# A recommender with history attention: users grouped by a rank over all partitions, user and item rows read as tokens

**Profiler page.** The page is one execution under the profiler, slowest core; times in us unless marked ns, Lnnn a source line. Parts: engine busy times, 40 slices in busy tenths (PEclk is TensorE's granted clock), DMA queues, the critical chain, the costliest instruction groups (busy, mean ns, idle before and its releaser), DMA issues.

```text
span 1176.6 us, 15863 instructions
## 1 busy us (share of the span) xinstructions
PE 738.9 (63%) x2654; PEld 407.5 (35%) x2655; DVE 634.9 (54%) x1929; ACT 398.8 (34%) x838; POOL 873.3 (74%) x902
## 2 busy tenths in 40 slices
PE   1556566676665665766657567666666677757665
PEld 1243333334332332433324333333333343424343
DVE  7705446456464554645556464646465665646443
ACT  0213333333332333333333333333343333333333
POOL 7777777777777777777777777777777777777770
PEclk9758888888788788887788888888787887777787
DMA  7661141111111111121111111111111111111210
GB/s 113 56 27 27 26 27 26 26 27 25 27 26 26 26 26 26 27 26 27 26 27 26 26 26 26 26 26 27 26 26 26 27 25 27 26 26 26 27 26 5
DMA packets 55774, 33.70 MB, mean 29 GB/s; under 512 B 40035, under 2 KB 40983, under 8 KB 55767
## 3 DMA queue, kind: packets, MB, share of 16 engines
q0 software_dynamic: 28800, 30.40, 17.2%
q1 hardware_dynamic: 22048, 2.47, 1.6%
q10 hardware_dynamic: 4919, 0.76, 0.5%
HBM read 33.08 MB, written 0.01 MB: 28 GB/s over the span
## 4 chain that ended last, share of the span: by engine, by line
POOL 62%; issue 28%; POOLq 6%; DVE 1%; PE 1%; DMA 1%; ACT 0%; DVEq 0%; ACTq 0%; SPq 0%
POOL hist_in L352 58%; POOLq L395 5%; POOL x_all L352 2%; POOL hist_ids L352 1%; POOLq L397 1%; DMA hist_in<-in_hist_W,idx 1%; DVE scratch L835 0%; POOLq L387 0%; DVE row_count L836 0%; POOLq L391 0%; DMA hist_nat<-in_history 0%; POOLq L402 0%; PE psT L675 0%; POOLq L75 0%; POOLq L392 0%
## 5 line engine op out<-in xcount | busy, mean ns | idle before, releaser
L352 POOL DMA_INDIRECT hist_in<-in_hist_W,idx x844 | 816.9, 968 | 257.1 <-issue 255.6
L675 PE MATMUL psT<-ident,hist_pe 128*128 128x128 f32 x452 | 103.1, 369 | 297.9 <-ACT hist_pe L534 297.8
L1031 DVE TENSOR_TENSOR pT<-psT,itemT 128x512 f32<-128x512 f32 x113 | 78.1, 692 | 251.3 <-ACT hT L563 210.9
L675 PEld LDWEIGHTS psT<-ident,hist_pe 128*128 128x128 f32 x452 | 64.8, 180 | 347.9 <-ACT hist_pe L534 333.8
L746 PE MATMUL psL<-itemT,w_item 128*128 (+1 forms) x226 | 185.0, 915 | 0.0
L534 ACT ACTIVATE hist_pe<-hist_in 128x512 f32 (+1 forms) x113 | 71.0, 628 | 298.2 <-SPq L334 298.0
L752 PE MATMUL psL<-hT,w_hist 128*128 128x512 f32 x226 | 154.4, 771 | 0.0
L1045 DVE TENSOR_REDUCE rows_x<-prod 128x585 f32 x113 | 135.4, 1198 | 17.9 <-DVE prod L1040 15.5
L1040 DVE TENSOR_TENSOR prod<-rows_x,e 128x585 f32<-128x585 f32 x113 | 87.2, 772 | 90.8 <-ACT e L570 54.3
L776 PEld LDWEIGHTS psS<-w,h 128*128 128x128 f32 x448 | 101.5, 278 | 96.4 <-issue 96.4
L762 PE MATMUL psL<-h,w 128*64 128x256 f32 x448 | 73.1, 405 | 91.1 <-ACT h L553 91.1
(11 more groups left out here) (198 smaller groups left out, 763.7 us busy)
## 6 DMA issues: line engine op xcount, KB each, us to landing
hist_in<-in_hist_W,idx POOLq DMA_INDIRECT x844, 2.4
idx<-rows_all SPq DMA_DIRECT2D x116, 4.0 KB
hist_nat<-in_history SPq DMA_DIRECT2D x4, 400.0 KB, 4.6
hist_ids<-in_history,hist_row POOLq DMA_INDIRECT x16, 3.6
x_all<-in_item_W,row_ids POOLq DMA_INDIRECT x16, 5.3
x_all<-in_user_W,row_ids POOLq DMA_INDIRECT x16, 5.4
dense_nat<-in_user_dense SPq DMA_DIRECT2D x1, 200.0 KB, 6.2
mw<-in_mW ACTq DMA_DIRECT2D x1, 128.0 KB
```

What stands on the lines that cost most here:

```text
L352: return pool.indirect_dma_start(out=dst, out_offset=None, in_=table, in_offset=bass.IndirectOffsetOnAxis(ap=ids, axis=0))
L675: ins = pe.transpose(psT[:, q * P:(q + 1) * P], hist_pe[:, q * P:(q + 1) * P], ident[:, :])
L1031: dve.tensor_tensor(pT[:, :].rearrange("p (q n) -> p q n", q=PAIRS), psT[:, :].rearrange("p (q n) -> p q n", q=PAIRS), item, ALU.mult).the ...
```

**Starting point.**

| | before |
|---|---|
| median of 3 runs | 1177.46 us (1176.17 to 1179.83) |
| span of the profiled execution | 1176.6 us |
| chain that ended last | POOL 62%, issue 28%, POOLq 6% |
| busy: POOL, PE, DVE, ACT | 873.3, 738.9, 634.9, 398.8 us |
| share of software DMA queue | 17.2% of 16 engines, 28,800 packets, 30.40 MB |
| mean granted TensorE clock | 0.816 of full speed |

**Task.**

```python
u_emb = user_W[user_id]          # 25000 x 64; ids drawn from 78 to 199964
i_emb = item_W[item_id]          # 62500 x 64; ids drawn from 202 to 499889
c_emb = cat_W[item_category]     # 1000 x 16
d_emb = dur_W[item_dur_bkt]      # 20 x 8
hist = hist_W[history_seq]       # 62501 x 64; 2048 x 200 ids
t = i_emb[:, None, :]
tb = jnp.broadcast_to(t, hist.shape)
feat = jnp.concatenate([hist, tb, hist * t, hist - t], axis=-1)
h = jax.nn.relu(feat @ aW0 + ab0)            # 256 -> 64
h = jax.nn.relu(h @ aW1 + ab1)               # 64 -> 32
scores = (h @ aW2 + ab2)[..., 0]
scores = jnp.where(history_seq == 0, -1e9, scores)
w = jax.nn.softmax(scores, axis=-1)
pooled = jnp.einsum('bl,bld->bd', w, hist)
x = jnp.concatenate([u_emb, i_emb, c_emb, d_emb, user_dense, item_dense, pooled], axis=-1)
h = jax.nn.relu(x @ mW0 + mb0)               # 244 -> 256
h = jax.nn.relu(h @ mW1 + mb1)               # 256 -> 128
return jax.nn.sigmoid((h @ mW2 + mb2)[..., 0])
```

**Change tried.** The host lays out user, item and history tables as one table, and puts constants, weights and dense features into a few packed arrays. A user's own user row and item row become two more tokens of its list (unless they are the last row of their table, which is a constant); since their keys sort first, they land in slots 0 and 1 of the group's first chunk, and VectorE extracts them from there. Group 0 is user 0 of every partition, unranked: its keys are made directly from the loaded ids, and 32 gathers are issued before any rank or plan is there. The other 1,920 users are ranked over all partitions: ScalarE makes signs of each token count against every possible count, TensorE sums them over the partitions with matrices of ones and of a triangle, and VectorE picks each user's rank. In each group's first chunk, 45 one-hot bf16 matmuls move the ids (in two bf16 parts) and the side features (in three) of the next group's 128 users into place. The 48 setup gathers are gone. The last-row score and the transposed item embedding are now worked out for each group in the chunks instead of once at the start, and the logits are returned to the users' natural order by a one-hot matmul for each group. The index load of a chunk is issued when the chunk three before it has landed, instead of four.

```diff
 # GpSimd
-            for g in range(EARLY):
-                history(g)
-            pool.wait_ge(ids_ready, 1)
-            for g in range(G):
-                rows(a["item_W"], row_ids[:, 1, g:g + 1], x_all[:, g + 1, X_ITEM:X_ITEM + D]).then_inc(emb_gathered, 16)
-            for g in range(EARLY, G):
-                history(g)
-            for g in range(G):
-                rows(a["user_W"], row_ids[:, 0, g:g + 1], x_all[:, g + 1, X_USER:X_USER + D]).then_inc(side_gathered, 16)
+            for p in range(DEPTH):
+                pool.wait_ge(sorted_, p + 1)
+                for j in range(SLOTS):
+                    slot_row(p, j)
             pool.wait_ge(plan_ready, 1)
             pool.wait_ge(slots_ready, 2)
...
-            with pool.Fori(0, pool.snap((total + (DEPTH - 1)) // DEPTH)) as i:
+            with pool.Fori(0, pool.snap((total + (DEPTH - 1)) // DEPTH - 1)) as i:
                 for p in range(DEPTH):
+                    used = pool.value_load(slots_of[0:1, bass.ds(i * DEPTH + (DEPTH + p), 1)], min_val=1, max_val=SLOTS)
                     pool.wait_ge(idx_loaded[p], (i + 1) * 16)
-                    pool.wait_ge(copied, i * (2 * DEPTH) + (2 * p + 2))
+                    pool.wait_ge(copied, i * (2 * DEPTH) + (2 * DEPTH + 2 * p + 2))
...
 # ScalarE
+            act.wait_ge(pool_zeroed, 1)
             act.wait_ge(zeroed, 1)
+            act.wait_ge(parts_ready, 1)
...
             act.wait_ge(landed, 1)
             copy_hist(0)
+            act.wait_ge(ui_ready, 1)
             copy_rows(0, 0)
...
 # TensorE, ranks over all partitions
+            for k in range(1, 4):
+                part = range((k - 1) * PART, k * PART)
+                pe.wait_ge(levels_ready, k)
+                for g in part:
+                    pe.matmul(psX[0:G, 0:W + 1], half_w[:, 0:G], same[:, g, :], start=(g == 0), stop=False)
+                    pe.matmul(psV[:, 0:W + 1], tri[:, :], same[:, g, :], start=(g == 0), stop=False)
+                pe.wait_ge(above_ready, k)
+                for g in part:
+                    ins = pe.matmul(psX[0:G, 0:W + 1], half_w[:, 0:G], above[:, g, :], start=False, stop=(g == G1 - 1))
...
+            def permute(g):
+                pe.wait_ge(pick_ready, g + 1)
+                pe.wait_ge(moved_ready, g + 1)
+                for k in range(G1):
+                    pe.matmul(psV[:, 0:VW], pick[:, k, :], v1[:, k, :], start=(k == 0), stop=False,
+                              skip_group_check=True)
+                    pe.matmul(psV[:, 0:VW], pick[:, k, :], v2[:, k, :], start=False, stop=False,
+                              skip_group_check=True)
+                    ins = pe.matmul(psV[:, L:VW], pick[:, k, :], v3[:, k, :], start=False, stop=(k == G1 - 1),
+                                    skip_group_check=True)
+                ins.then_inc(perm_done, 1)
...
                 add_hist(t + 1)
+                if kind == 0:
+                    permute(g)
+                if kind == 1:
+                    layer0(g)
+                if kind == 2:
+                    layer1(g)
+                    logit(g)
+                    look_up(g)
+                    to_natural(g)
...
 # VectorE
+            dve.wait_ge(hist_loaded[0], 16)
+            chain(dve.tensor_scalar(key_row[:, :], hist_nat[:, 0, :], float(LAST), -float(NH), ALU.min, ALU.max))
+            chain(dve.tensor_copy(moved[:, 0:L], key_row[:, :]))
+            prepare(0, moved[:, 0:L], 0.0, 0)
+            dve.wait_ge(pool_zeroed, 1)
+            count_last(0, 0)
...
+            sort_step(0, idx[0][:, :])
+            sort_step(1, idx[1][:, :])
...
+            sort_step(2, idx[2][:, :])
...
+            sort_step(3, idx[3][:, :])
...
+            pick_group()
...
+            dve.sem_inc(parts_ready, 1)
...
+                go_on(t5, half5, dve.compute_val(dve.snap((t5 + 1) % 2)))
+                dve.wait_ge(landed, t5 + 2)
+                extract(g + 1, dve.compute_val(dve.snap((t5 + 1) % DEPTH)))
+                softmax(t5, last_chunk)
+                dve.wait_ge(item_kept, g + 2)
+                times_item(g + 1, t5 + 1)
```

More of the change, by code:

```diff
@@ L35, with attention_columns, mlp_columns, const_columns @@
 PAD_KEY = 0.25
+SIDE_HEAD = 2
+SIDE_TAIL = 4
+def attention_columns(D, H1, H2):
+    at, cols = 0, {}
+    for name, n in (("hist", 2 * D), ("diff", 2 * D), ("prod", 2 * D), ("item", 2 * H1), ("w1", 2 * H2), ("w2", 4),
+                    ("b0", 1), ("b1", 1), ("b2", 1), ("diff_lo", H1), ("last_col", 1), ("last_row", D + 1),
+                    ("last_user", D), ("last_item", D)):
+        cols[name] = (at, at + n)
+        at += n
+    return cols, at
+def mlp_columns(M0, M1, NV, CD):
+    at, cols = 0, {}
+    for name, n in (("mw0", 2 * M0), ("mw_cd", M0), ("mw1", 2 * M1), ("mw2", 1), ("mb0", 2), ("mb1", 1), ("mb2", 1),
+                    ("tab", (NV + 1) * CD)):
+        cols[name] = (at, at + n)
+        at += n
+    return cols, at
+def const_columns(W, G1, NV):
+    at, cols = 0, {}
+    for name, n in (("ident", P), ("iota", P), ("levels", W + 1), ("earlier", G1 * G1), ("vocab", NV + 1),
+                    ("lane", 1), ("below", 1), ("top", 1), ("span", 1)):
+        cols[name] = (at, at + n)
+        at += n
+    return cols, at
 def build(nc, a, out):
     B, L = a["history"].shape
-    LAST = a["hist_W"].shape[0] - 1
-    D = a["hist_W"].shape[1]
+    D = a["table"].shape[1]
+    NU, NI = a["sizes"][0], a["sizes"][1]
+    NC_, ND = a["sizes"][2], a["sizes"][3]
+    NH = a["table"].shape[0] - NU - NI
+    LAST = NH - 1
     G = B // P
-    MAXC = L // SLOTS
+    G1 = G - 1
+    W = L + SIDE_HEAD
+    MAXC = -(-W // SLOTS)
+    SPAN = MAXC * SLOTS
     T = G * MAXC + DEPTH
-    LAST_KEY = -(LAST + 1.0)
+    BASE = NU + NI
+    LAST_KEY = -(BASE + LAST + 1.0)
     DUMMY = 2
     NK = (G * MAXC + MAXC) * SLOTS
[L50 to L62, removed]
+    DC, DD = a["sizes"][4], a["sizes"][5]
+    H1, H2 = a["sizes"][6], a["sizes"][7]
+    FD = a["sizes"][8]
+    M0, M1 = a["sizes"][9], a["sizes"][10]
+    SW = SIDE_HEAD + FD + SIDE_TAIL
+    S_CAT, S_DUR, S_P, S_G = (SIDE_HEAD + FD + k for k in range(SIDE_TAIL))
+    XB = FD + D
     NV = -(-NC_ // P)
@@ new lines, in build, with of @@
+        mw = sb("mw", [P, MWID])
+        plan_c = sb("plan_c", [G, 2 * G + 2 + T])
+        def of(tile, cols, name, rows=slice(0, P)):
+            return tile[rows, cols[name][0]:cols[name][1]]
+        ident = of(cst, ccols, "ident")
+        iota = of(cst, ccols, "iota")
+        levels = of(cst, ccols, "levels")
+        earlier = of(cst, ccols, "earlier")
+        vocab0 = ccols["vocab"][0]
+        lane = of(cst, ccols, "lane")
+        c_below = of(cst, ccols, "below")
+        c_top = of(cst, ccols, "top")
@@ new lines, in build @@
+        c_span = of(cst, ccols, "span")
+        scan = plan_c[:, 0:2 * G + 1]
+        limit = plan_c[:, 2 * G + 1:2 * G + 2]
+        starts = plan_c[:, 2 * G + 2:2 * G + 2 + T]
+        w_hist, w_diff, w_prod, w_item = (of(aw, acols, k) for k in ("hist", "diff", "prod", "item"))
+        w1, w2 = of(aw, acols, "w1"), of(aw, acols, "w2")
+        b0, b1, b2 = of(aw, acols, "b0"), of(aw, acols, "b1"), of(aw, acols, "b2")
+        lo_rows = slice(0, D)
+        w_diff_lo, last_col = of(aw, acols, "diff_lo", lo_rows), of(aw, acols, "last_col", lo_rows)
@@ new lines, in build @@
+        tie_n = sb("tie_n", [P, G1])
+        rank0 = sb("rank0", [P, G1])
+        rank = sb("rank", [P, G1])
+        pick = sb("pick", [P, G1, P], BF16)
+        moved = sb("moved", [P, W])
+        side_all = sb("side_all", [P, G + 2, SW])
+        reach = sb("reach", [G, W])
+        max_col = sb("max_col", [G, 1])
+        top0 = sb("top0", [1, 1])
+        chunks_i = sb("chunks_i", [G, 1], I32)
+        chunks_i2 = sb("chunks_i2", [G, 1], I32)
+        chunks_f = sb("chunks_f", [G, 1])
+        plan = sb("plan", [1, 96], I32)
@@ L98, in build @@
         slots_of = sb("slots_of", [1, T], I32)
[L99 to L131, removed]
+        key = sb("key", [P, W])
         key_wrap = sb("key_wrap", [P, L])
         key_row = sb("key_row", [P, L])
+        pad_row = sb("pad_row", [P, L])
         top8 = sb("top8", [P, SLOTS])
@@ new lines, in _, with refill @@
+            sp.dma_start(side_nat[:, :, :], grouped(a["side"])).then_inc(side_loaded, 16)
+            sp.dma_start(aw[:, :], a["attention"]).then_inc(weights_loaded, 16)
+            sp.dma_start(mw[:, :], a["mlp"]).then_inc(mlp_loaded, 16)
+            sp.wait_ge(slots_ready, 2)
+            total = load_total(sp)
+            rounds = sp.snap((total + (DEPTH - 1)) // DEPTH)
+            seen_to = [sp.alloc_register(f"seen_to{p}") for p in range(DEPTH)]
+            AHEAD = DEPTH - 1
+            def refill(t, p):
+                sp.wait_ge(sorted_, t + (AHEAD + 1))
+                first = (t + AHEAD) * SLOTS
+                cols = slice(first, first + SLOTS) if isinstance(t, int) else bass.ds(first, SLOTS)
```

(161 more changed lines are left out.)

1113 lines of the change are left out of this document (557 added, 556 removed).

**Forecast.** GpSimd's almost back-to-back indirect gathers were taken to bound the kernel: 1177.5 - 63.6 (start) + 8 (stall) - 62.3 (fewer gathers) + 3 (leaks) = 1062.6 us, predicted as 1063 us, range 1042 to 1092.

**Effect.** Change in run time: -5.7%.

The kernel after took 1110.82 us (median of 4 runs, 1106.28 to 1115.64); beside it the kernel before took 1178.35 us. The ratio is 0.9431, with a 95% interval of 0.9395 to 0.9466: 67.5 us faster, where 114.9 had been forecast (1063 us, range 1042 to 1092). The profiled execution took 1115.64 us with a span of 1113.4 us; it was the slowest of the four, so the two spans differ by 63.2 us, a little less than the medians.

A forecast was written before the change was run, and what follows sets the result against it.

The forecast's parts named there:

- the bound: Whole kernel: GpSimd issues gathers almost back to back, 1.272 us each, and new per-group work rides in the other engines' slack.
- the start: Set-up: group 0 needs no rank, so its first gather comes at 13 us instead of 76.6, gaining 63.6 us.
- the number of gathers: All 16 groups: about 795 gathers, 49 fewer, with users sorted over all partitions; a gain of 62.3 us.
- the price of a gather: GpSimd's history gathers: each costs 1.272 us, taken from the kernel before and used to price the 49 fewer.
- the stop after the first 32 gathers: After set-up: VectorE finishes ranks, side rows and tables before the first chunk's buffer is released, costing 8 us.
- strongest way to a slower time: At each of 16 groups: added work exceeds the slack, stopping GpSimd 8 us or more; about 1190 us (slower: 0.03).
- The tail behind the last gather: End of the kernel: the time following the last gather stays at 26.3 us, as before the change.
- the 3 us allowed for leaks: Per-group matmuls, masks and item extraction: they ride in the slack with four buffers, with 3 us allowed for leaks.

**Why the prediction was right on the direction and wrong on the size.**

The kernel became 67.5 us faster because ranking the users over all partitions instead of within each one makes the groups' longest users shorter, so that GpSimd issues fewer gathers. With the ranks within partitions alone put back, the kernel issued 863 gathers instead of 804 and took 1176.8 us, 0.9984 of the kernel before: the rest of the change together has no measurable worth. The 63.25 us of the earlier start (first history gather at 13.38 instead of 76.63 us) are given back by a stop of GpSimd, by longer gathers, and by gathers that the tokens for user and item rows and the unranked first group add (863 against the 844 of the kernel before, both ranked within partitions).

The forecast of 1063 us had the bound, the start and nearly the number of gathers right. It failed above all on the price of a gather, kept at 1.272 us and measured at 1.301 (23.2 us in sum), because the new VectorE operations were counted for VectorE alone; then on the stop after the first 32 gathers, put at 8 us and measured at 18.0.

- *The bound: GpSimd's chain of gathers sets the time, and the new work of the other engines rides in the slack.* Right for the engines' own time. After the set-up, GpSimd's waits for buffers come to 21.8 - 18.0 = 3.8 us in the whole run, though each group now has 45 one-hot matmuls, an extraction and its own masks. The forecast's strongest way to a slower time, GpSimd stopped at every group by work that exceeds the slack, did not come. But half of the slack is gone: ScalarE's waits for landed data ahead of its first copy of each chunk came to 298.0 us before the change and to 149.6 us after it.

```profile
L534 ACT ACTIVATE hist_pe<-hist_in 128x512 f32 (+1 forms) x113 | 71.0, 628 | 298.2 <-SPq L334 298.0
...
L517 ACT ACTIVATE hist_pe<-hist_in 128x512 f32 (+1 forms) x108 | 67.6, 626 | 168.1 <-SPq L420 149.6
```

- *The start: first gather at 13 us.* Right, 13.38. But the full gain was booked, and much of it is not to be had alone: when the first gather was held back to 40.06 us, the kernel became only 11.7 us slower, not 26.7, because the stop behind the first 32 gathers vanished.
- *The stop: 8 us between the 32nd gather and the next, until VectorE's set-up lets the first buffer go.* Wrong, 18.0, and one of 2.2 us later. The step that failed was the length of VectorE's set-up, which was only estimated as a whole. It ended at 69.3 us; the first buffer was released behind it, by a copy of ScalarE that ended at 71.7 us. Four wide operations in it (a split, a product, a reduction and the one-hot) take 3.27, 3.33, 3.32 and 2.16 us, and 5.5 us more it stands idle for TensorE's sums of the ranks. That the stop is this work and counts in the end is shown by moving some 6.8 us of it into that idle time, in a kernel whose one-hot is made by 15 tensor_scalar operations: the stop fell from 18.9 to 8.0 us and the time from 1093.7 to 1086.5 us. Moving the work behind the first chunk instead only handed the stop to the next buffer (13.1 us): the last gather came 2.7 us earlier, and the time stayed (1110.78 us).
- *The number: 795 gathers.* Nearly right, 804, one of which only fills the last round of four chunks. By the input ids the fifteen ranked groups need 736 (735 forecast), while the longest user of the unranked first group has 67 tokens, not 60: the first group happens to hold the longest user of all. Nine gathers at 1.272 us are 11.4 us.
- *The price of a gather: 1.272 us, as before.* Wrong, and the largest miss: 1.301, or 23.2 us over 804 gathers. The added VectorE work was priced as time on VectorE, where there was room; its effect on GpSimd was not priced. The one-hot that picks each group's users, a VectorE tensor_tensor with two operands in SBUF, 2.15 us long, holds up the gather that starts beside it: 15 gathers took 1.76 to 3.0 us. With the same one-hot made by 15 tensor_scalar operations the gathers' busy time fell by 18.3 us and the kernel took 1093.7 us instead of 1110.8. The kernel before had the sign of it already: its mean of 968 ns lay over the 0.94 us that most gathers took, and its gather of 1.41 us at 102.84 us began inside a tensor_tensor of 0.77 us, also with two operands in SBUF:

```profile
102.68 0.77 DVE L1040 TENSOR_TENSOR prod<-rows_x,e 128x585 f32<-128x585 f32 x1 [0.65 <-ACT e L570]
...
102.84 1.41 POOL L352 DMA_INDIRECT hist_in<-in_hist_W,idx  x1 [0.30 <-issue]
```

- *The tail behind the last gather: 26.3 us, as before.* Wrong by 7.5 us, 33.8. By the input ids the last group has 41 tokens, five chunks of eight and one of a single gather; with the padding gather, the last two chunks are gathered 1.25 us apart, while ScalarE's copies of the chunks stand 5 to 13 us apart. So more computation is left at the last gather than before the change. This is read from the trace; no run tests it.

ScalarE's copies of the last four chunks in the kernel after, in time order; those without idle time before them did not wait for data:

```profile
1068.79 0.63 ACT L517 ACTIVATE hist_pe<-hist_in 128x512 f32 x1 [1.83 <-SPq L420]
1082.14 0.62 ACT L517 ACTIVATE hist_pe<-hist_in 128x512 f32 x1
1089.43 0.62 ACT L517 ACTIVATE hist_pe<-hist_in 128x512 f32 x1
1094.47 0.62 ACT L517 ACTIVATE hist_pe<-hist_in 128x512 f32 x1
```

The misses add up, in us against the forecast: stops 12.2, number 11.4, price 20.2 beyond the 3 us allowed for leaks, tail 7.5, start 0.4; together 51.7, which is the forecast gain of 114.9 less the 63.2 by which the profiled spans differ.

The Trainium skill, "SBUF — State Buffer", section "Who interferes with whom", says that a VectorE instruction with two SBUF inputs contends with a GpSimd instruction that reads SBUF. This case's trace agrees, with the 3.00 us gather beside the 2.16 us one-hot. The same section infers that a tensor_tensor does not hold up the making of a DMA's descriptors; the gathers of 1.76 to 3.00 us show otherwise for this indirect DMA, and the measurement decides.

**What to carry to other kernels.**

When one engine's queue of gathers sets the pace, count the gathers first, and price each new operation of the other engines twice: by its own time, and by what it does to a gather that starts beside it. An earlier start is worth only what the buffers behind it can take: ask when the first buffer comes free, and sum the set-up work that frees it, operation by operation. Regrouping the work so that the longest member of each group is near its mean was worth more here than everything done to the start.

**What the runs showed of the hardware that was not expected.**

In these runs what stretches a gather is that the VectorE operation beside it reads two tensors from SBUF, not how long that operation is. Where the set-up block had been moved behind the first chunk, three operations of the same length ran beside gathers. The timeline of VectorE and GpSimd in that kernel:

```profile
57.61 3.28 DVE L1117 TENSOR_TENSOR v<-wide_f,v 128x3000 bf16<-128x3000 f32 x1
60.92 3.33 DVE L1120 TENSOR_TENSOR wide_f<-same,psV 128x3045 f32<-128x3045 bf16 x1
64.28 3.32 DVE L1123 TENSOR_REDUCE rank<-wide_f 128x15 f32<-128x3045 f32 x1
...
57.43 1.07 POOL L435 DMA_INDIRECT hist_in<-in_table,idx  x1 [0.30 <-issue]
58.81 2.89 POOL L435 DMA_INDIRECT hist_in<-in_table,idx  x1 [0.30 <-issue]
62.01 0.94 POOL L435 DMA_INDIRECT hist_in<-in_table,idx  x1 [0.31 <-issue]
63.25 0.94 POOL L435 DMA_INDIRECT hist_in<-in_table,idx  x1 [0.30 <-issue]
64.50 0.94 POOL L435 DMA_INDIRECT hist_in<-in_table,idx  x1 [0.30 <-issue]
```

The gather that starts inside the tensor_tensor with both inputs in SBUF takes 2.89 us and ends 0.8 us after it; those inside the tensor_tensor with one input in PSUM (psV) and inside the reduction take 0.94 us.

The rest of the kernel after bears this out. Each chunk has a product of two operands in SBUF and a reduction behind it, here about 881 us:

```profile
880.44 0.77 DVE L1049 TENSOR_TENSOR prod<-rows_x,e 128x585 f32<-128x585 f32 x1 [0.65 <-ACT e L575]
880.52 1.51 POOL L435 DMA_INDIRECT hist_in<-in_table,idx  x1 [0.30 <-issue]
881.36 1.20 DVE L1054 TENSOR_REDUCE rows_x<-prod 128x585 f32 x1
882.33 0.94 POOL L435 DMA_INDIRECT hist_in<-in_table,idx  x1 [0.30 <-issue]
```

Of the 51 gathers that start inside this product, 49 take 1.01 to 1.53 us, and each of these ends 0.8 us after it. The 100 that start inside the reduction, and the 44 that start inside the chunk's other product (0.69 us, one operand in PSUM), all take 0.94 or 0.95 us. A gather that had begun 0.18 us before an operation was hardly touched (1.07 us at 57.43), while one that had begun 0.03 us before the one-hot took the full 3.00 us; what decides between these was not tested.
